# Attention written out unit by unit in another order, with merged transposes and output banks, and batch norm moved to GpSimd

## The diff under test

The programs of attention for TensorE, VectorE and ScalarE, before a loop over the four units of a batch with conditions, are written out unit by unit, with the steps in another order. A unit's maxima take 32 columns per block of tokens instead of 128, so that one transpose turns all four; ScalarE then copies them in four pieces of 32x128 instead of one of 32x512. Two units share one output bank (16 of 32 columns each), so that the copy to o_s, the four transposes and the normalization run once per two units; wo's rows are permuted on the host to fit. The batch norm goes from VectorE to GpSimd. The ranks of the routing take 5 matmuls instead of 8. The diff below is cut: ScalarE's and VectorE's orders are left out, and TensorE's is shown to the middle of its third unit; the value work and the routing's steps move in the same way.

```diff
-        mpad = sa("mpad", [P, 2, QT, P])
+        mpad = sa("mpad", [P, 2, QT, 32])
...
-        rinv = sa("rinv", [P, QT, HG])
+        rinv = sa("rinv", [P, QT, 2 * HG])
...
-            def batch_norm(b, nb):
-
-                reach(dve, ln_std, b, 1, nb + 3)
-                reach(dve, turned_lo, b, 1, nb)
-                reach(dve, copied, b, 1, nb)
-                for q in range(QT):
-                    last = dve.tensor_scalar(xn_b[:, q, :], batch_rows(b, nb, q), mv[:, q, 0:1], rstd[:, q:q + 1],
-                                             ALU.subtract, ALU.mult)
-                last.then_inc(normed, 1)
...
-                    dve.tensor_reduce(mpad[:, m % 2, step // 2 * 2 + i, 96 + 2 * a:98 + 2 * a],
+                    dve.tensor_reduce(mpad[:, m % 2, step // 2 * 2 + i, 2 * a:2 * a + 2],
...
             def normalize(b, m):
 
-                reach(dve, ot_mm, b, 4, m + 1)
-                if m % 4 == 0:
+                reach(dve, ot_mm, b, 2, m // 2 + 1)
+                if m % 4 == 1:
                     reach(dve, ont_mm, b, 1, m // 4)
-                o = ps[:, T_, :].rearrange("p (q j c) -> p q j c", q=QT, j=HG)
+                o = ps[:, T_, :].rearrange("p (q k c) -> p q k c", q=QT, c=16)
                 dve.reciprocal(rinv[:, :, :], o[:, :, :, DK]).then_inc(rinv_done, 1)
-                reach(dve, rinv_done, b, 4, m + 1)
-                dve.tensor_tensor(on[:, :, 32 * (m % 4):32 * (m % 4) + 32].rearrange("p q (j d) -> p q j d", d=DK),
-                                  o[:, :, :, 0:DK], rinv[:, :, :].unsqueeze(3).to_broadcast([P, QT, HG, DK]),
+                reach(dve, rinv_done, b, 2, m // 2 + 1)
+                cols = slice(64 * (m % 4 // 2), 64 * (m % 4 // 2) + 64)
+                dve.tensor_tensor(on[:, :, cols].rearrange("p q (k d) -> p q k d", d=DK), o[:, :, :, 0:DK],
+                                  rinv[:, :, :].unsqueeze(3).to_broadcast([P, QT, 2 * HG, DK]),
                                   ALU.mult).then_inc(on_done, 1)
...
-                pool.tensor_copy(vx[:, HG * (m % 4):HG * (m % 4) + HG, 0:DK],
+                at = slice(16 * (m % 2), 16 * (m % 2) + DK)
+                pool.tensor_copy(vx[:, HG * (m % 4):HG * (m % 4) + HG, at],
                                  v_all[:, 0, cols].rearrange("p (h d) -> p h d", d=DK)).then_inc(vx_done, 1)
-                pool.tensor_tensor(vl[:, m % 4, :, 0:DK],
+                pool.tensor_tensor(vl[:, m % 4, :, at],
                                    v_all[:, 1, cols].rearrange("p (j d) -> p j d", d=DK),
                                    cst[:, C_QUAD:C_QUAD + HG].unsqueeze(2).to_broadcast([P, HG, DK]),
                                    ALU.mult).then_inc(vl_done, 1)
...
             def batch_inverse_std(b, nb):
                 reach(pool, ln_var, b, 1, nb + 3)
                 inverse_std(b + nb + 3, slice(0, QT))
+                reach(pool, ln_std, b, 1, nb + 3)
+                reach(pool, turned_lo, b, 1, nb)
+                reach(pool, copied, b, 1, nb)
+                for q in range(QT):
+                    row = xs[:, bass.ds((b + nb) * QT + q, 1), :].rearrange("p a d -> p (a d)")
+                    last = pool.tensor_scalar(xn_b[:, q, :], row, mv[:, q, 0:1], rstd[:, q:q + 1],
+                                              ALU.subtract, ALU.mult)
+                last.then_inc(normed, 1)
...
             def q_max_rows(b, m):
 
                 reach(act, mt_mm, b, 4, m + 1)
-                act.activation(qs[96:128, m % 4, :], ps[96:128, M_, :], ACT.Copy).then_inc(qmax_done, 1)
+                for q in range(QT):
+                    last = act.activation(qs[96:128, m % 4, P * q:P * q + P], ps[32 * q:32 * q + 32, M_, 0:P], ACT.Copy)
+                last.then_inc(qmax_done, 1)
 
...
-                reach(act, ot_mm, b, 4, g)
+                reach(act, ot_mm, b, 2, g // 2)
...
             def turn_max(b, m):
                 reach(pe, max_done, b, 32, 8 * m + 8)
                 reach(pe, qmax_done, b, 4, m)
-                reach(pe, v_done, b, 1, m // 4 + 1)
+                reach(pe, v_done, b, 1, (m - 1) // 4 + 1)
                 if m % 4 == 0:
                     reach(pe, lg_done, b, 1, m // 4 - 1)
                 if m % 4 == 1:
                     reach(pe, rank_read, b, 1, m // 4 - 1)
-                for q in range(QT):
-                    last = pe.transpose(ps[:, M_, P * q:P * q + P], mpad[:, m % 2, q, :], ident)
-                last.then_inc(mt_mm, 1)
+                pe.transpose(ps[:, M_, 0:P], mpad[:, m % 2, :, :].rearrange("p q c -> p (q c)"), ident).then_inc(mt_mm, 1)
...
                 reach(pe, exp_done, b, 20, 5 * m + (1, 5, 5, 5, 5)[t])
                 if t == 0:
-                    reach(pe, os_done, b, 4, m)
+                    if m % 2 == 0:
+                        reach(pe, os_done, b, 2, m // 2)
                     reach(pe, vx_done, b, 4, m + 1)
                     reach(pe, vl_done, b, 4, m + 1)
-                    last = pe.matmul(ps[:, O_, :], vl[:, g, :, :], pf[:, n % RP, :], start=True, stop=False,
+                    last = pe.matmul(ps[:, O_, :], vl[:, g, :, :], pf[:, n % RP, :], start=m % 2 == 0, stop=False,
                                      skip_group_check=True)
                 else:
...
             def turn_out(b, m):
-                reach(pe, os_done, b, 4, m + 1)
-                reach(pe, on_done, b, 4, m)
-                if m % 4 == 0:
-                    reach(pe, x1_done, b, 1, m // 4)
+                reach(pe, os_done, b, 2, m // 2 + 1)
+                reach(pe, on_done, b, 2, m // 2)
                 if m % 4 == 1:
+                    reach(pe, x1_done, b, 1, 0)
+                    if b == 0:
+                        pe.wait_ge(xlo_done, 2)
+                else:
                     reach(pe, turned_lo, b, 1, m // 4)
-                if b == 0 and 0 <= m < QT - 1:
-                    pe.wait_ge(xlo_done, m + 2)
+                    if b == 1:
+                        pe.wait_ge(xlo_done, QT)
                 for q in range(QT):
                     last = pe.transpose(ps[:, T_, P * q:P * q + P], o_s[:, P * q:P * q + P], ident)
                 last.then_inc(ot_mm, 1)
...
 
                 pe.wait_ge(routing_set, 6)
                 pe.wait_ge(sel_done, b + 1)
+                if b < B - 2:
+                    pe.wait_ge(v_done, b + 3)
                 picks = sel[:, QT * b:QT * b + QT, :]
                 for t in range(QT):
-                    pe.matmul(ps[:, M_, QT * NE:QT * NE + NE], one_b[:, :], picks[:, t, :], start=t == 0,
-                              stop=t == QT - 1, skip_group_check=True)
-                pe.matmul(ps[:, M_, 0:QT * NE], up_b[:, :], picks.rearrange("p t e -> p (t e)"), start=True, stop=True,
-                          skip_group_check=True)
-                for t in range(QT - 1):
-                    n = QT - 1 - t
-                    last = pe.matmul(ps[:, M_, NE * (t + 1):QT * NE].rearrange("p (a e) -> p a e", e=NE), one_b[:, :],
-                                     picks[:, t:t + 1, :].to_broadcast([P, n, NE]), start=False, stop=True,
-                                     skip_group_check=True)
+                    pe.matmul(ps[:, M_, NE * (t + 1):QT * NE + NE].rearrange("p (a e) -> p a e", e=NE), one_b[:, :],
+                              picks[:, t:t + 1, :].to_broadcast([P, QT - t, NE]), start=t == 0, stop=False,
+                              skip_group_check=True)
+                last = pe.matmul(ps[:, M_, 0:QT * NE], up_b[:, :], picks.rearrange("p t e -> p (t e)"), start=False,
+                                 stop=True, skip_group_check=True)
                 last.then_inc(rank_mm, 1)
 
...
                 last = b == B - 1
-                for g in range(NG):
-                    next1, next2 = not last or g + 1 < NG, not last or g + 2 < NG
-                    scores(b, g, 2)
-                    if next2:
-                        keys(b, g + 2)
-                    if next1:
-                        score_rows(b, g + 1, 1)
-                    if g == 0 and b >= 2:
-                        rank_rows(b - 2)
-                    if g == 3 and not last:
-                        values(b, 1)
-                    if g == 1 and b:
-                        turn_batch(b, -1)
-                    if b == 0 and g >= 2:
-                        turn_block(g)
-                    scores(b, g, 3)
-                    if next1:
-                        score_rows(b, g + 1, 2)
-                    if b == 0 and g == 1:
-                        turn_block(g)
-                    if g == 1 and b:
-                        project(b, -1)
-                    if g == 2 and b:
-                        turn_normed(b, -1)
-                    scores(b, g, 4)
-                    if next1:
-                        score_rows(b, g + 1, 3)
-                    if next2:
-                        queries(b, g + 2)
-                    if next1:
-                        turn_max(b, g + 1)
```

(191 more changed lines are left out.)

160 lines of the change are left out of this document (92 added, 68 removed).

## What the kernel has to compute

```python
# x (4, 512, 128); context ctx (4, 154, 128); 16 heads of 8 columns; 16 experts, 2 per token
def xattn(Q, K, V, ..., attn_mask):
    q = (Q @ Wq.T + bq).reshape(Bq, Lq, 16, 8).transpose(0, 2, 1, 3)      # k, v alike
    scores = jnp.einsum('bhqd,bhkd->bhqk', q, k) / jnp.sqrt(8.)
    scores = jnp.where(mask == 0, -jnp.inf, scores)
    out = jnp.einsum('bhqk,bhkd->bhqd', jax.nn.softmax(scores, axis=-1), v)
    return out.transpose(0, 2, 1, 3).reshape(Bq, Lq, D) @ Wo.T + bo
def ffn(x, ...):
    logits = x @ Wg                       # the two best experts per token, softmax of their logits as gates
    for e in range(16):
        y = y + ((silu(x @ W1[e] + b1[e]) * (x @ W11[e] + b11[e])) @ W2[e] + b2[e]) * gates[:, e, None]
    z = silu(x @ Ws1 + bs1) * (x @ Ws11 + bs11) @ Ws2 + bs2                # the shared expert
    return y + z
x = x + xattn(layernorm(x), ctx, ctx, ..., mask)
x = x + ffn(layernorm(x), ...)
```

## Where the time went without the edit

| what | value |
|---|---|
| time, median of 3 runs (lowest to highest) | 283.51 us (283.43 to 283.58) |
| the profiled execution's own time, and its span | 283.66 us, span 281.9 us |
| PE busy over the span | 262.7 us (93%) |
| DVE, ACT, POOL busy | 205.0 us (73%), 149.7 us (53%), 147.6 us (52%) |
| granted TensorE clock | 0.997 of full speed |
| chain of waits that ended last | PE 75%, DVE 15% |
| attention | about 20 to 155 us; routed tiles from 198 us |
| row maxima (L600, DVE, 128 times) | 55.7 us, 476 ns each |
| GpSimd, one operation on 128x160 (L835) | 483 ns |
| ScalarE, the unit's maxima into qs, 32x512 (L1020) | 591 ns |
| ScalarE, the output bank into o_s, 128x512 (L1039) | 588 ns |
| VectorE, one batch-norm operation on 128x128 (L411) | 352 ns |

### Its profile

The page is one execution under the profiler, slowest core; times in us unless marked ns, Lnnn a source line. Parts: engine busy times, 40 slices in busy tenths (PEclk is TensorE's granted clock), DMA queues, the critical chain, the costliest instruction groups (busy, mean ns, idle before and its releaser), DMA issues.

```text
span 281.9 us, 5905 instructions
## 1 busy us (share of the span) xinstructions
PE 262.7 (93%) x1753; PEld 199.6 (71%) x1753; DVE 205.0 (73%) x725; ACT 149.7 (53%) x316; POOL 147.6 (52%) x244
## 2 busy tenths in 40 slices
PE   7889899999899999899997998998799999999994
PEld 7755466566566565575554466797799999999984
DVE  2989565665867877878877798842487778877876
ACT  2536787665765575755665564311454555545430
POOL 3496725755344325448760567572066666666640
PEclk9999999999999999999999999999999999999998
DMA  5999980949895000001000011156739969595456
GB/s 194 391 356 395 404 353 5 100 49 105 212 393 194 0 3 0 0 3 38 30 12 0 30 51 38 38 144 192 232 80 282 298 181 316 147 288 194 128 192 213
DMA packets 28494, 44.25 MB, mean 157 GB/s; under 512 B 2752, under 2 KB 16064, under 8 KB 28464
## 3 DMA queue, kind: packets, MB, share of 16 engines
q1 hardware_dynamic: 21808, 36.57, 38.9%
q0 software_dynamic: 6656, 7.31, 12.0%
HBM read 27.05 MB, written 14.73 MB: 148 GB/s over the span
## 4 chain that ended last, share of the span: by engine, by line
PE 75%; DVE 15%; issue 3%; ACT 3%; DMA 2%; POOL 1%; DVEq 0%; ACTq 0%; POOLq 0%
PE ps L1516 8%; PE ps L1522 7%; PE ps L1533 7%; PE ps L1219 7%; PE ps L1247 6%; PE ps L1261 5%; PE ps L1257 4%; DVE mpad L600 4%; PE ps L1437 4%; PE ps L1217 4%; PE ps L1231 3%; PE ps L1163 3%; PE ps L1165 3%; PE ps L1164 3%; PE ps L1245 3%
## 5 line engine op out<-in xcount | busy, mean ns | idle before, releaser
L600 DVE TENSOR_REDUCE mpad<-ps 128x2 f32<-128x312 f32 x128 | 55.7, 476 | 23.7 <-PE ps L1219 23.2
L962 POOL DMA_INDIRECT result_rows<-yo,dest x47 | 45.1, 960 | 34.3 <-DVE yo L794 33.7
L835 POOL TENSOR_SCALAR ks<-k_stack,cst 128x160 fp32r<-128x160 f32 x64 | 30.0, 483 | 52.6 <-DVE k_stack L572 52.6
L1027 ACT ACTIVATE pf<-ps 128x512 f32<-128x512 f32 x80 | 46.3, 598 | 14.0 <-PE ps L1261 10.7
L889 POOL DMA_INDIRECT slot_rows<-xr,slot x32 | 31.4, 982 | 21.0 <-issue 20.4
L1219 PE MATMUL ps<-ks,qs 96*128 96x312 f32 x128 | 40.9, 381 | 0.7 <-DVE mpad L600 0.4
L1247 PE MATMUL ps<-qs,ks 128*128 128x512 f32 x64 | 32.9, 516 | 0.5 <-ACT pf L1027 0.5
L1148 ACT ACTIVATE e_s<-ps,wu 128x128 f32<-128x128 f32 x62 | 19.4, 364 | 21.9 <-PE ps L1516 21.9
L1533 PE MATMUL ps<-wd,e_h 128*128 (+1 forms) x188 | 28.6, 276 | 0.6 <-DVE yo L794 0.6
L1219 PEld LDWEIGHTS ps<-ks,qs 96*128 96x128 f32 x128 | 24.1, 194 | 5.5 <-issue 2.9
L1533 PEld LDWEIGHTS ps<-wd,e_h 128*128 128x128 f32 x188 | 24.7, 192 | 0.8 <-issue 0.8
(11 more groups left out here) (198 smaller groups left out, 603.7 us busy)
## 6 DMA issues: line engine op xcount, KB each, us to landing
wu<-w_biased SPq DMA_DIRECT2D x31, 322.0 KB, 4.5
wr<-w_up SPq DMA_DIRECT2D x1, 5152.0 KB, 25.6
w_biased<-wr SPq DMA_DIRECT2D x1, 5152.0 KB, 16.7
slot_rows<-zero SPq DMA_DIRECT2D x1, 3120.0 KB, 27.9
xg<-slot_rows SPq DMA_DIRECT2D x12, 260.0 KB, 4.1
wd<-w_down SPq DMA_DIRECT2D x1, 2048.0 KB, 12.0
xo<-result_rows SPq DMA_DIRECT2D x3, 512.0 KB, 5.7
xs<-bor POOLq DMA_DIRECT2D x1, 1024.0 KB, 11.3
```

Of the source, the lines that this page charges most:

```text
L600: dve.tensor_reduce(mpad[:, m % 2, step // 2 * 2 + i, 96 + 2 * a:98 + 2 * a], ps[:, KS_ + i, 0:2 * SKM].rearrange("p (c k) -> p c k", c=2) ...
L835: pool.tensor_scalar(ks[:, HG * (m % 4) + j, :], k_stack[:, m % 2, :], cst[:, C_SELM + j:C_SELM + j + 1], cst[:, C_SELO + j:C_SELO + j + 1 ...
L962: pool.indirect_dma_start(out=result_dram[:, :], out_offset=bass.IndirectOffsetOnAxis(ap=dest[:, n:n + 1], axis=0), in_=yo[:, n % RO, :], ...
L1027: act.activation(pf[:, n % RP, :], ps[:, ST_ + n % 2, :], ACT.Exp, scale=DK ** -0.5).then_inc(exp_done, 1)
```

## On the chip

Run time went down by 2.9%.

The changed kernel takes 275.76 us (median of 4 runs, 274.13 to 276.89), the kernel before beside it 283.54 us. The ratio is 0.9714, with a 95% interval of 0.966 to 0.9769: 7.8 us faster. The profiled execution took 275.41 us, its span is 273.6 us.

What follows compares the result with a forecast made beforehand. TensorE was taken to bound attention: 80 transposes at 0.11 us make 8.8 us, four fifths expected to arrive, with some 0.5 us returned by the last batch norm. 283.5 - 7 = 276.5 us, range 272.0 to 281.0 us.

Steps and rivals of the forecast that it cites:

- What bounds attention: In attention TensorE sets the pace, busy 28.95 and 28.80 of 30 us; what leaves it comes off the time.
- What the transposes are worth: In attention, 48 fewer transposes for the maxima and 32 fewer for the outputs, 0.11 us each: 8.8 us.
- ScalarE has room: In attention ScalarE, busy 19 of 30 us, can take three more small copies per unit, losing every other output-bank copy.
- VectorE's room: In attention VectorE, busy 24 of 30 us, has room and loses the batch norm and half its normalizations.
- The price of the last batch norm: Behind the last batch, four GpSimd operations near 0.4 us, 1.6 us against VectorE's 1.33 us, return some 0.5 us.
- The norm inside attention: Inside attention VectorE loses the batch norm but has room anyway; no gain was booked for it.
- The rest of attention's surroundings: Behind attention, an earlier end is passed on: the shared expert's work is unchanged and GpSimd's sends run beside it.
- The other side: In attention each of 16 units can wait for exponents, 0.6 us each: 19 against 8.8 us, near 285 us; slower 0.10.

## Review

### Why the prediction was right in its number, and where its steps failed

The prediction was 276.5 us in a range of 272 to 281, and 275.76 us were measured. That the number held is luck: two errors stood against each other. Attention became 12.4 us shorter, where I had counted on 8.8 us at most and booked 7, and 4.1 us were lost behind it, where I had put 0.5.

- **What bounds attention.** I said that TensorE sets the pace, because it was busy for 28.95 and 28.80 of 30 us. That step failed. In the old order two branches ran side by side for 2.1 us of each unit, from the queries to the second score tile, and were equally long within 0.2 us in the units looked at: on TensorE the transposes of the maxima, a weighting and the transposes of the outputs; on ScalarE the upper part of the queries (0.78 us), the copy of the maxima (0.59 us) and an exponent (about 0.6 us). The chain of waits went through TensorE's branch, and it alone was in the sum. With ScalarE's copy alone split into four pieces, 0.17 us longer, the kernel took 286.28 us, 2.7 us more or 0.17 us for each of 16 units. So ScalarE's branch bounded the unit as much as TensorE's, and what left TensorE's alone was worth nothing. The rest of a unit is mostly TensorE's own work, and no run tested what an instruction that leaves that part is worth.
- **What the transposes are worth.** I put 0.11 us on each of 80. In the old order they were worth nothing, since all of them lay beside ScalarE's branch: with 32 of them gone for the outputs the kernel took 283.36 us against 283.6 us, and with 48 gone for the maxima it took 291.04 us, since ScalarE's copies in four pieces from four blocks of partitions grow from 0.59 to 1.10 us. With both it took 290.57 us.
- **"ScalarE has room".** By its busy time, 19 of 30 us, yes; but the copies lay in a branch without slack. Room on average is not room in a loop. VectorE's room was no room in the loop either: with the norm alone taken from it the last maxima came 1.3 us earlier.
- **The main cause of the gain is the new order, together with the merged work.** It places four or all five weightings of a unit between the turning of the maxima and the next unit's scores, where the old order had one weighting and the outputs' transposes, so that ScalarE's copies run beside more of TensorE's work. With merged maxima and the norm on VectorE the new order (with the three matmuls per batch that the ranks lost) takes 277.23 us and the old one 290.57 us. Without the merged maxima it is 280.12 against 283.36 us. In the new order the merge of the maxima pays: putting the four transposes and the single copy back costs 2.0 us (277.79 us, with intervals that just overlap) and turns the last maxima 2.3 us later. I had put 5.3 us on these 48 transposes. In all, the last maxima came at 140.09 us instead of 152.44 us, 12.4 us earlier.
- **The price of the last batch norm.** I put it at 0.5 us, with 0.4 us for each of GpSimd's four operations. They took 0.79 us each, 3.15 us together against 1.33 us on VectorE. TensorE waited 3.1 us for them, and the granted clock behind that was 0.61 over 3 us, with matmuls at the lower level of 1.2 GHz (0.43 us each instead of 0.23 us). Of the 12.4 us 4.1 went before the routed tiles. The norm's own 1.8 us and 1.3 us of slower matmuls behind it make 3.1 of them (with matmuls on zeros in that wait the clock behind it stayed at 1.00, and the way from the normed to the routed rows took 26.86 instead of 28.26 us); about 1 us goes with an earlier fall of the clock, to 0.67 from 145 to 150 us in attention's last unit, where the trace has several waits of TensorE of under 1 us, the first of them 0.5 us for the batch norm of the third batch. With four transposes of the maxima again, and no such fall there, the way from the last maxima to the normed rows was 20.74 us instead of 21.68 us. I had put nothing on the clock. With the norm on VectorE for the last batch alone the kernel took 271.38 us, 4.4 us less; some 2.9 us of that are the last norm's by the profiled spans, and the rest goes with the fall of the clock in attention, which that kernel's trace does not have. Of all that was tried this is the version to keep. Of the clock's loss the Trainium skill (TensorE: Matmul & The Clock Gate, Part 1) says that a gate lets all or half of the 2.4 GHz pulses through, by how busy TensorE has lately been; the 0.43 and 0.23 us agree with its two levels.
- **The norm inside attention.** I had credited VectorE with nothing for it, since it had room. In the changed kernel with every norm back on VectorE the time was 277.23 us, 1.5 us more, although the tail was 3.4 us shorter. There the move pays, and part of what it pays is that VectorE no longer stands in line for GpSimd's inverse deviation (3.5 us in three waits).
- **The rest of attention's surroundings.** That an earlier end of attention is passed on through the shared expert and the sends held: the last batch's sends started 8.3 us earlier, the routed rows came 8.3 us earlier, and the span is 8.3 us shorter.
- **The other side.** I had named weightings that wait for their last exponent, up to 19 us. It did not come about: between 20 and 140 us ScalarE's exponents are about 0.6 us of the chain of waits in all.

What stays open: why GpSimd needs 0.79 us for 128x128 here and 0.48 to 0.54 us for 128x160 in the key stacks. Multiplying first did not change it; with the same operands an addition for the subtraction was not tried. Nor was the new order tried without the shared bank, so the bank's own worth there is not known, nor without the shorter ranks. Why the clock fell in attention's last unit in some executions and not in others is open too: it did in the changed kernel's trace, and not in the one with the last norm alone on VectorE.

### What to carry to other kernels

Before counting an instruction that leaves the busiest engine, walk one period of the loop through all engines and see what the next period's first instruction waits for. A profile's chain shows one branch, and another may be as long. Lengthening one suspected link by a known amount, and comparing with the number of periods, shows in one run whether it has slack. That it has none does not make it the only one. A merge that saves on one engine and splits work on another belongs together with an order that gives the other engine something to hide behind. Work that is moved to a slower engine to relieve a full one should be moved where it is hidden, and left where the pipeline drains.

### What the runs showed of the hardware

- ScalarE's four copies of 32x128 out of one bank overlapped when they were read from the partitions that they were written to (0.76 us for four, the median of one 258 ns) and did not when each was read from another block of 32 partitions (1.10 us for four, 267 ns each). The two forms also differ in the columns of the bank that they read (four ranges against one), and which of the two ends the overlap is not shown.
- GpSimd's operation with two per-partition scalars on 128x128 took 0.79 us in the traces of three kernels, 2.2 times VectorE's 0.35 us. The Trainium skill (GPSIMD Engine Reference, 4.1 Engine selection) has an elementwise operation with one input at roughly line rate on GpSimd. The 0.79 against 0.35 us do not agree with that, and the measurement decides.
- A wait of TensorE of 1.2 us before the normed rows left the granted clock at 1.00; waits of about 3.1 us there were followed by matmuls that added 0.43 us instead of 0.23 us, and made the way to the routed rows 1.3 to 2.8 us longer (28.26 to 29.80 us against 26.96). The length of it differed from kernel to kernel with the same wait, which may be part of why the changed kernel's own runs spread over 274.13 to 276.89 us, with mean granted clocks of 0.994 to 0.981.
- The granted clock fell behind short waits too: in the last unit of attention of the changed kernel it was 0.67 from 145 to 150 us, with TensorE busy for 3.70 of the 5 us before and no wait of 1 us in them.
